# Waits, zero transfers and the order of tile pairs in the first half of a two-layer decoder kernel

**Trace summary.** One profiled execution on the slowest core, in us unless ns is written; L12 is line 12 of the kernel. 1 busy time (PEld: TensorE's weight loads), 2 busy tenths in 40 slices (PEclk: granted clock), 3 DMA queues, 4 the chain that ended last, 5 costly groups with the idle time before them and its releaser, 6 DMA issues. The chain is left out here.

```text
span 1970.5 us, 25248 instructions
## 1 busy us (share of the span) xinstructions
PE 1596.6 (81%) x7536; PEld 1349.5 (68%) x7536; DVE 1161.5 (59%) x2159; ACT 872.2 (44%) x1723; POOL 834.5 (42%) x607
## 2 busy tenths in 40 slices
PE   6789999959796965444498989989899899889887
PEld 5568878848685844333377768767777687677776
DVE  3254564544444557677977778678686886852110
ACT  2232432424242435564465555646556556632221
POOL 1011121111211224657858567486585775860000
PEclk9889999979898986676798999989999899999998
DMA  6720000020302012332230100110001001000000
GB/s 244 305 88 14 3 11 14 3 75 4 91 3 64 12 52 81 110 108 62 89 116 28 26 16 18 23 27 20 21 21 25 21 13 27 23 15 0 1 6 6
DMA packets 72918, 92.92 MB, mean 47 GB/s; under 512 B 38476, under 2 KB 51840, under 8 KB 71440
## 3 DMA queue, kind: packets, MB, share of 16 engines
q1 hardware_dynamic: 67856, 68.92, 12.2%
q10 hardware_dynamic: 3456, 18.95, 2.4%
q0 software_dynamic: 1536, 4.21, 0.7%
HBM read 63.93 MB, written 28.11 MB: 47 GB/s over the span
## 5 line engine op out<-in xcount | busy, mean ns | idle before, releaser
L291 PE MATMUL psum<-h,sb_f_h 128*128 128x256 f32 x2048 | 458.0, 384 | 19.1 <-DVE xmlp_p L395 7.0
L291 PEld LDWEIGHTS psum<-h,sb_f_h 128*128 128x128 f32 x2048 | 392.2, 193 | 75.9 <-ACT h L1809 9.1
L1062 POOL TENSOR_TENSOR hc<-hs,cs 128x1024 f32<-128x1024 f32 x128 | 301.4, 2354 | 209.6 <-DVE hs L1393 190.2
L1393 DVE TENSOR_TENSOR_SCAN hs<-hs,h_carry,psum 128x256 f32<-128x256 f32 x512 | 340.6, 728 | 56.8 <-ACT hs L1771 42.5
L1067 POOL TENSOR_TENSOR y<-y,hc 128x1024 f32<-128x1024 f32 x128 | 301.0, 2352 | 22.1 <-issue 22.1
L1771 ACT ACTIVATE hs<-dt,sb_v_alog 128x256 f32<-128x256 f32 x512 | 216.1, 496 | 8.6 <-POOL hc L1062 5.4
L1802 ACT ACTIVATE h<-psum,sb_v_s 128x256 f32<-128x256 f32 x128 | 53.5, 469 | 266.6 <-PE psum L291 265.9
L1386 DVE TENSOR_TENSOR psum<-wdt,psum 128x1024 f32<-128x1024 f32 x128 | 156.5, 1222 | 13.0 <-PE psum L2261 3.0
L291 PE MATMUL psum<-xmlp_xT,sb_f_w 128*128 128x256 f32 x512 | 123.1, 405 | 9.3 <-ACTq L280 8.1
L291 PEld LDWEIGHTS psum<-xmlp_xT,sb_f_w 128*128 128x128 f32 x512 | 103.9, 204 | 27.4 <-ACT xmlp_xT L274 7.2
L291 PE MATMUL psum<-attnffn_xT,sb_a_Wk 128*128 128x256 f32 x256 | 65.8, 403 | 25.0 <-PEq L129 16.1
(11 more groups left out here) (264 smaller groups left out, 2994.6 us busy)
## 6 DMA issues: line engine op xcount, KB each, us to landing
rows_dram<-xg ACTq DMA_DIRECT2D x24, 771.0 KB, 10.2
cs<-c_dram SPq DMA_DIRECT2D x64, 256.0 KB, 3.4
we<-in_e_W SPq DMA_DIRECT2D x32, 384.0 KB, 3.5
sb_f_h<-in_f_h SPq DMA_DIRECT2D x16, 512.0 KB, 6.2
xg<-rows_dram SPq DMA_DIRECT2D x32, 128.5 KB, 2.9
rows_dram<-xo SPq DMA_DIRECT2D x32, 128.0 KB, 3.5
sb_f_w<-in_f_w SPq DMA_DIRECT2D x3, 1024.0 KB, 8.2
x_in<-in_x SPq DMA_DIRECT2D x8, 256.0 KB, 2.9
```

What stands on the lines that cost most here:

```text
L291: last = pe.matmul(ps[:, j * CH:(j + 1) * CH], w[:, k, m * P:(m + 1) * P], rhs[:, k, :], start=k == 0, stop=k == kt - 1)
L1062: SM["hc"].by(pool.tensor_tensor(out=hc[:], in0=hs[:, n % HS], in1=cs[:, k % 2, n % 2].unsqueeze(1).to_broadcast([P, KI, CH]), op=ALU.mult))
L1393: ins = dve.tensor_tensor_scan(h[:, j, :], h[:, j, :], b_n[:, j, :], h_carry[:, j, n:n + 1], ALU.mult, ALU.add)
```

**Starting point.**

| what | value |
|---|---|
| median of 3 runs | 1973.4 us (1971.51 to 1977.86) |
| the profiled execution's own time | 1972.22 us |
| its span in the trace | 1970.5 us |
| TensorE matmul busy | 1596.6 us (81%) |
| VectorE, ScalarE, GpSimd busy | 1161.5 us, 872.2 us, 834.5 us |
| granted TensorE clock, whole span | 0.909 of full speed |
| TensorE busy in 0 to 50, 50 to 100 and 100 to 150 us | 33.11, 35.47 and 41.16 us of 50 |
| TensorE busy in 200 to 400 us | 190.13 us of 200 |
| TensorE busy in 400 to 450, 500 to 550, 600 to 650 us | 29.94, 37.33, 33.52 us of 50 |
| the 24 zero transfers | 771 KB each, 18.95 MB with their queue |

**Reference program.**

```python
def layer_0(x, ctx):
    # L0_attn: gated linear attention, then an FFN, both with their own residual
    y = layernorm(x, g1, b1)
    q, k, v, g = y @ Wq + bq, y @ Wk + bk, y @ Wv + bv, sigmoid(y @ Wg + bg)
    state_t = decay * state_{t-1} + k_t * v_t          # along the 1024 tokens
    x2 = x + (g * q * state * DH ** -0.5) @ Wo + bo
    a = x2 + gelu(layernorm(x2, g2, b2) @ W1 + b1) @ W2 + b2
    x = norm(x + a)
    # L0_xattn: softmax attention, 16 heads of 16, keys and values from ctx
    x = norm(x + xattn(x, ctx, ctx))
    # L0_ffn: eight experts, the best one per token
    sel, rw = argmax(x @ gate_w.T), sigmoid(max(x @ gate_w.T))
    x = norm(x + expert[sel](x * rw))
    return x                                            # layer 1 follows: scan, xattn, MLP
```

**Modification.**

- Zeros: the source is a memset view of the expert weights' tile (`we`) in place of the rows' tile (`xg`). The first batch's region is filled by 6 transfers of 1.58 MB (ScalarE, two at a time), the second batch's by 8 of 1.18 MB (SyncE, two in each of iterations 1 to 4). Before, 24 of 771 KB were issued ahead of the first loop.
- GpSimd waits for the first batch's zeros at its scatter, no longer ahead of the loop.
- The second context's keys and values are made behind the first norm's transposes (`begin(1)`), not behind the first FFN.
- The input of chunk `it + 2` is asked for ahead of the last tile pair of an iteration, and the first such input ahead of the table; the two residual sums of a chunk are made at the end of the iteration before.
- The wait for the scattered rows moves from ahead of the FFN's residual to behind it (first loop), or to the next iteration's write of `x_2` (later iterations).
- The wait for all banks of the tile pairs' ring moves into the last iteration, behind its first products.
- The first pair of an iteration takes its place later on every engine, and the ring's plan with it.

The diff, without unchanged lines that only stand between:

```diff
@@ -500,8 +500,8 @@
 ...
         x_dram = t["x"].rearrange("b (t p) d -> (b t) p d", p=P)
-        rows_v = rows_dram.rearrange("(p n) w -> p (n w)", p=P)
-        FILLS = BATCH * REGION // P // (EPI * TT)
+        rows_v = rows_dram.rearrange("(b p n) w -> b p (n w)", b=BATCH, p=P)
+        FILLS, FILL_1 = 6, 2 * CPB
         out_v = out.rearrange("b (t p) d -> (b t) p d", p=P)
 ...
@@ -572,6 +572,7 @@
 ...
             we = alloc(la, "we", [P, EPI, TT, 3 * EPW])
+            zeros = we[:].rearrange("p a b n -> p (a b n)")[:, 0:REGION // P // FILLS * ROW]
             xs = alloc(la, "xs", [P, TT, D])
 ...
@@ -596,7 +597,7 @@
 ...
             table = alloc(la, "table", [1, 2, SLOTS], mybir.dt.int32)
-            s_zeros, s_filled, s_sent, s_kept_pos = (sem(n) for n in ("fill_zeros", "rows_filled", "rows_sent", "pos_kept"))
+            s_filled, s_filled_1, s_sent, s_kept_pos = (sem(n) for n in ("rows_filled", "rows_filled_1", "rows_sent", "pos_kept"))
             s_e_in, s_sorted = [sem(f"pair_in_{i}") for i in range(EPI)], [sem(f"pair_out_{i}") for i in range(EPI)]
 ...
@@ -612,10 +613,11 @@
 ...
                 plan = [("xTq", "act", 1), ("xq", "act", 1)]
-                plan += [(f"s{i}_{h}", "dve", 2) for i in range(TT) for h in range(2)] + e[0][0:1]
-                plan += [(f"pT0_{g}", "act", 1) for g in range(3)] + [("pv0", "act", 1)]
-                plan += [(f"pT1_{g}", "act", 1) for g in range(3)] + e[0][1:2] + [("pv1", "act", 1), ("ao", "dve", 1)] + e[0][2:3]
-                plan += e[1][0:1] + [("xTe", "act", 1)] + e[1][1:2] + [("lg", "dve", 1)] + e[2][0:1] + e[1][2:3]
+                plan += [(f"s{i}_{h}", "dve", 2) for i in range(TT) for h in range(2)]
+                plan += [(f"pT0_{g}", "act", 1) for g in range(3)] + e[0][0:1] + [("pv0", "act", 1)]
+                plan += [(f"pT1_{g}", "act", 1) for g in range(3)] + [("pv1", "act", 1), ("ao", "dve", 1)]
+                plan += e[0][1:2] + e[1][0:1] + e[0][2:3]
+                plan += [("xTe", "act", 1)] + e[1][1:2] + [("lg", "dve", 1)] + e[2][0:1] + e[1][2:3]
                 plan += [("rk", "dve", 1)] + e[2][1:3]
 ...
@@ -791,23 +793,32 @@
 ...
                 load_kv(sp, 0, s_kv)
+                def fill_1(k):
+                    n = REGION // P // FILL_1 * ROW
+                    sp.dma_start(rows_v[1, :, bass.ds(sp.snap(k * n), n)], zeros[:, 0:n]).then_inc(s_filled_1, 16)
 ...
                     keep_pos(it - 1)
+                    for i in range(2):
+                        fill_1(2 * it - 2 + i)
+                chunk_in(CPB + 2)
+                sp.wait_ge(s_filled_1, FILL_1 * 16)
                 table_made(0)
 ...
                 for it in range(CPB + 1, NCH):
-                    if it + 1 < NCH:
-                        chunk_in(it + 1)
                     X.s["oaT"].wait(sp, it - 1, 1)
 ...
                     for q in range(q0, min(q0 + EPI, PAIRS)):
+                        if q == q0 + EPI - 1 and it + 2 < NCH:
+                            chunk_in(it + 2)
                         tiles_out(q)
 ...
@@ -944,7 +955,7 @@
 ...
                 pool.memset(zero[:], 0.0)
-                pool.memset(xg[:], 0.0)
+                pool.memset(zeros, 0.0)
                 for e in range(NE):
 ...
@@ -986,10 +997,12 @@
 ...
-                def scatter(c):
+                def scatter(c, filled=None):
 ...
                     X.s["sig"].wait(pool, c, 1)
+                    if filled:
+                        pool.wait_ge(*filled)
                     index(pos_f)
 ...
@@ -1000,22 +1013,23 @@
 ...
-                def turn(it, nxt, pairs):
+                def turn(it, nxt, pairs, filled=None):
                     c = it - 1
-                    attn_residuals(it)
                     if nxt:
 ...
                     X.ln_pool(pool, c, 1)
+                    F.ln_pool(pool, it, 1)
+                    ffn_residual(it)
                     for q in pairs[0:1]:
                         pair_norm(q)
-                    F.ln_pool(pool, it, 1)
-                    ffn_residual(it)
                     for q in pairs[1:2]:
                         pair_norm(q)
-                    scatter(c)
+                    scatter(c, filled)
                     F.ln_pool(pool, it, 2)
+                    if nxt:
+                        attn_residuals(it + 1)
                     for q in pairs[2:3]:
 ...
@@ -1025,9 +1039,10 @@
 ...
                 F.ln_pool(pool, 0, 2)
-                pool.wait_ge(s_filled, FILLS * 16)
+                attn_residuals(1)
                 with pool.Fori(1, CPB + 1) as it:
-                    turn(it, True, [])
+                    turn(it, True, [], (s_filled, FILLS * 16))
+                pool.wait_ge(s_filled_1, FILL_1 * 16)
                 with pool.Fori(CPB + 1, CPB + 3) as it:
 ...
@@ -1290,13 +1305,15 @@
 ...
                     linear_attention(it, 3)
+                    if pairs:
+                        dve.wait_ge(s_sent, c * (TT * 16))
+                    X.residual_ln(dve, c, "ao", x_1, 1, x_2[:, :, 0:D])
                     for q in pairs[0:1]:
                         pair_hidden(q, "0", c)
-                    X.residual_ln(dve, c, "ao", x_1, 1, x_2[:, :, 0:D])
+                    attention_out(it)
                     for q in pairs[0:1]:
 ...
                         pair_norm(q, "0")
-                    attention_out(it)
                     for q in pairs[1:2]:
 ...
@@ -1308,8 +1325,9 @@
 ...
                         pair_hidden(q, "2", c)
-                    dve.wait_ge(s_sent, c * (TT * 16) + TT * 16)
                     ffn_out(it)
+                    if not pairs:
+                        dve.wait_ge(s_sent, c * (TT * 16) + TT * 16)
                     for q in pairs[2:3]:
 ...
@@ -1317,9 +1335,10 @@
 ...
                 F.ring = ring_f
-                for j in range(1, NP):
-                    linear_attention(0, j)
+                linear_attention(0, 1)
+                linear_attention(0, 2)
                 begin(1)
+                linear_attention(0, 3)
                 attention_out(0)
 ...
@@ -1637,33 +1657,33 @@
 ...
+                    n = REGION // P // FILLS * ROW
                     for k in ks:
-                        act.dma_start(rows_v[:, k * EPI * TT * ROW:(k + 1) * EPI * TT * ROW], xg[:].rearrange("p a b n -> p (a b n)")
-                                      ).then_inc(s_filled, 16)
+                        act.dma_start(rows_v[0, :, k * n:(k + 1) * n], zeros).then_inc(s_filled, 16)
 ...
                     X.query_act(act, c)
-                    for q in pairs[0:1]:
-                        pair_rows(q)
                     keys_gates(it, 2)
 ...
                     X.exp_act(act, c, 1, 1)
+                    keys_gates(it, 3)
+                    for q in pairs[0:1]:
+                        pair_rows(q)
+                    X.move_act(act, c, 0)
                     for q in pairs[0:1]:
                         pair_moved(q, "0", c)
-                    keys_gates(it, 3)
-                    X.move_act(act, c, 0)
                     X.mixed_act(act, c, 0)
                     X.move_act(act, c, 1)
-                    for q in pairs[0:1]:
-                        pair_gate(q, "0", c)
                     X.mixed_act(act, c, 1)
 ...
                         begin(it + 1)
+                    for q in pairs[0:1]:
+                        pair_gate(q, "0", c)
                     for q in pairs[1:2]:
 ...
@@ -1689,13 +1709,14 @@
 ...
                 act.wait_ge(s_const, 1)
-                fill(range(0, FILLS // 2))
                 begin(1)
+                context.keep_act(act, 1)
                 keys_gates(1, 0)
+                fill(range(0, 2))
                 ffn_begin(0)
+                fill(range(2, 4))
                 ffn_hidden(0)
-                context.keep_act(act, 1)
-                fill(range(FILLS // 2, FILLS))
+                fill(range(4, FILLS))
                 with act.Fori(1, CPB + 1) as it:
 ...
@@ -2113,9 +2134,12 @@
 ...
-                def turn(it, nxt, pairs):
+                def turn(it, nxt, pairs, ring_before=None):
                     c = it - 1
                     qkvg(it, 1, "kgv")
+                    if ring_before is not None:
+                        ring_before.finish(pe)
+                        X.ring.start(pe)
                     cross_begin(c)
 ...
@@ -2125,26 +2149,25 @@
 ...
                     qkvg(it, 2, "vq")
-                    qkvg(it, 3, "k")
+                    qkvg(it, 3, "kg")
+                    X.turn_pe(pe, c, 0)
+                    qkvg(it, 3, "v")
                     for q in pairs[0:1]:
                         pair_turned(q, "0", c)
-                    qkvg(it, 3, "g")
-                    X.turn_pe(pe, c, 0)
-                    qkvg(it, 3, "v")
                     X.mix_pe(pe, c, 0)
                     X.turn_pe(pe, c, 1)
-                    for q in pairs[0:1]:
-                        pair_in(q, "0", c)
                     qkvg(it, 3, "q")
 ...
```

(10 more changed lines are left out.)

**Effect.** The edit saved 3.4% of the run time.

The changed kernel takes 1907.57 us (median of 4 runs, 1900.17 to 1911.97) beside 1973.51 us for the kernel before (median of 4); the ratio is 0.9663, 95% interval 0.9640 to 0.9686. The profiled execution took 1909.62 us, its span is 1907.9 us, TensorE is busy for 1589.3 us (83%), and the granted clock is 0.921.

The account below looks back on a forecast made before the run. TensorE was taken to bound the stretch, its gaps being what can be won: 18 + 17 + 8 + 13 + 10 = 66 us, less 6 us for collisions, so 1973 less 60 is 1913 us, range 1893 to 1940.

Parts of the forecast that it names:

- the start: Before the first loop: removing TensorE's waits of 8.8 and 5.8 us, plus 4 us for slowed matmuls, gives 18 us.
- the ring's wait: At the tile pairs' ring: TensorE's one 14.3 us wait for the whole ring, spread over the next uses, gives back 13 us.
- The late input: Turn into the loop with tile pairs: input asked for ahead of the tiles gives 17 us, next iteration 8 us.
- The scatter's wait: Ahead of the FFN's residual: the wait for scattered rows holds TensorE, also a little in each first-loop iteration; 10 us.
- The collision of zeros and scatter: First loop: zeros run beside the scatter; with new waits from the first pair's later place, 6 us against the gain.
- The way to end slower: Zeros delay scatter and input in four iterations, late pair stalls three: 12 us each, 84 against 66, 1991 us; slower 0.03.
- The first tile pair's later place: In the second loop: could put new waits there, part of the 6 us set against the gain.

**Why the prediction was right, and which of its terms were not.**

The forecast was 1913 us with a range of 1893 to 1940 us, from 66 us of removed gaps of TensorE less 6 us of new collisions. The time is 1907.6 us. The main cause is the one forecast: TensorE's matmuls stayed as they were, and most of its waits behind transfers in the first half went. Up to the last chunk's query product, where the first half ends, the traces differ by 66.5 us. TensorE runs 2,910 matmuls there in both, and its idle time falls from 116.5 to 63.2 us, which is 53.3 us of the 66.5. The other 13.2 us are matmuls that run faster: they keep TensorE busy for 582.0 us before and 568.8 us after, at a mean granted clock of 0.93 and 0.98 of full speed. The forecast allowed 4 us for slow matmuls and took nearly all else from idle time. The second half, where only one wait of VectorE was added, was 3.9 us longer in the profiled execution, which is within what it varies by. That the sum came so near is in part luck: the start was forecast 10 us too low and the ring's wait 8 us too high. The terms one by one:

- **The start, 18 us forecast, about 28 us measured.** It gained 30.4 us up to the second chunk, of which about 2 us, an estimate from the loop's iterations, belong to the moved scatter wait of the first iteration. The forecast took TensorE's two waits, 8.8 us until the second context's keys and values were stored and 5.8 us until the first attention's values were loaded, and 4 us for slow matmuls. It left out that the next input was queued behind the late loads of the values, so that VectorE waited 9.7 us for it. And it allowed little for TensorE's clock: the granted clock was 0.80 of full speed from 90 to 115 us and 0.85 from there to 150 us, behind these gaps, while after the change it is 1.00 from 60 to 130 us; the eight matmuls of the first score product take 4.47 us behind a gap of 5.75 us, at a granted clock of 0.50, and 2.24 us at full speed after the change. How the 30 us divide among these was not measured. Neither the early context nor the split of the zeros does it alone: with the context made late again the start was 18.0 us longer, and with all zeros (the transfers that clear the region of the routed rows) ahead of the loop again 18.6 us longer, so without either one only 12 us of the 30 us are left. With the late context, TensorE waited 6.3 us for its store even beside half the zeros; with the early context and all the zeros, it waited 17.9 us for the values, whose loads ran beside them. A kernel with both put back was not run.
- **The late input, 17 and 8 us forecast, 15.0 and 5.6 us measured** by asking for it late again. The forecast was that the input for the next chunk, queued behind the transfers of expert tiles, held VectorE and through it the scores. The mechanism was right; the second size was too high because VectorE still waits 2.1 us for that input after the change, and the scores, which still stand 6.4 us, also wait for VectorE's own order.
- **The ring's wait, 13 us forecast, 4.9 us measured.** In proportion this was the term most wrong: the whole 14.3 us that TensorE waited for all PSUM banks of the tile pairs was put down to the place of that wait. With the wait put back ahead of the last iteration TensorE stood 9.6 us there, and the iteration was only 4.9 us longer, since another wait of 3.9 us stands at the new place. The other 4.7 us of the 14.3 us were gone already. In the trace before, TensorE went on 0.6 us after VectorE had finished the last pair's norm, which stood behind a wait of 8.9 us for the scatter; in the kernel with the ring's wait put back VectorE has no wait for the scatter there. So that part was most likely the scatter's; it was not tested apart from the pairs' new order.
- **The scatter's wait, 10 us forecast, about 16 us as an estimate, and far more beside the zeros.** The forecast was that VectorE, which waited ahead of the FFN's residual until the routed rows were scattered, held TensorE. Without zeros in the loop, an iteration takes 72.4 us with the wait ahead of the residual (the kernel before) and 70.3 us with it behind; four of these 2 us, and the 4.9 and 2.5 us that putting the wait back cost in the two iterations with tile pairs, make 16 us. The 2 us are uncertain by about 1 us. With the zeros in the loop, putting the wait back cost 7.1 us an iteration, and the kernel took 1947.35 us. The wait's new place is thus what the zeros' new place depends on.
- **The collision of zeros and scatter, part of the 6 us held against the gain.** It happened as feared: beside the zeros the scatter lands in 9.1 us instead of 3.9 us. But by then little waits for it: VectorE stands 3.1 us for it in the whole loop, in two waits, and the three iterations were 0.7 to 3.3 us longer in five kernels than without zeros in the loop. The input, which was feared for as well, held VectorE nowhere in the changed kernel's loop. The way to end slower, 12 us in each of seven iterations, needed a wait that the same change had moved; with that wait put back, the loss was 7 us in each loop iteration.
- **The first tile pair's later place** was feared to cost something. With the old place put back the kernel took 1899.37 us, ratio 0.9638 (0.9597 to 0.9679) against 0.9663 (0.9640 to 0.9686): it neither costs nor gives anything that can be told apart.

In the two iterations with three tile pairs, the losses of the parts put back one by one (input, scatter's wait, ring's wait, first pair) add up to 20.5 and 13.3 us, against the 21.4 and 12.7 us that the change gained there, so the parts that were not put back alone matter little in that stretch. Two rows carry the start's late input and the ring's older cause, both of the kernel before: VectorE's waits from 110 to 165 us, and its timeline from 590 to 665 us.

```profile
DVE attnffn_in_stats L225 <- DMA x_in<-in_x: 9.7, 1, 9.7
```

```profile
608.93 0.69 DVE L257 TENSOR_TENSOR attnffn_r<-psum,x_b 128x512 f32<-128x512 f32 x1 [8.92 <-DMA rows_dram<-x,pos_i]
...
616.05 0.99 DVE L239 TENSOR_SCALAR xo<-psum,experts_mv,experts_rstd 128x256 f32<-128x256 f32 x2 [1.40 <-POOL experts_rstd L252]
```

The lines of the transfer view from 100 to 400 us tell of the scatter, first before and then after (KB don't apply; the last number is the median us from issue to landing):

```profile
rows_dram<-x,pos_i POOLq DMA_INDIRECT x8, 3.9
```

```profile
rows_dram<-we SPq DMA_DIRECT2D x8, 1156.5 KB, 8.2
...
rows_dram<-x,pos_i POOLq DMA_INDIRECT x8, 9.1
```

VectorE's waits from 100 to 640 us, after, show what still waits for it in the loop:

```profile
DVE kv L1176 <- DMA rows_dram<-x,pos_i: 3.1, 2, 1.7
```

The Trainium skill, page "DMA: Bandwidth & Descriptors", section "Queues, rings and completion order", says that each transfer engine goes round between the queues that have work for it, a packet at a time. The trace agrees in kind: the scatter, on a queue of its own, still lands 5.2 us later while the zeros run on another.

**What to carry to other kernels.**

Here, moving a bulk transfer out of a crowded start into a loop was nearly free because nothing in the loop waited early for a small transfer that starts at the same time: with such a wait left in place an iteration took 78.6 us instead of 71.4 us. Look for that wait first and move it behind the work that doesn't need it. A gap is booked on the wait that ended last, and behind it may stand another: ask what is left of it once each other part of the change is in. Of the 14.3 us booked on the ring, 9.6 us were left once the other parts were in, and moving the ring's wait won 4.9 us. In a queue that is served in order, an input that is wanted soon goes ahead of bulk that is wanted later, even where each transfer by itself is short.

**What the runs showed of the hardware that was not expected.**

Small loads suffered from bulk already at their issue: the twelve loads of the values (0.1 to 9.6 KB each) held SyncE's queue for 10.5 us when the zeros were nearly through, for 25.2 us beside 9.5 MB of zeros and for 31.8 us beside 19 MB, though the loads and the zeros are issued from different engines. They suffered again behind it: beside the 19 MB, the values came 18 us after the last issue, and a 256 KB input took 18.0 us to land instead of 2.8 us. And the second half, as good as unchanged, took from 1265.5 to 1277.4 us in eight profiled executions, so that differences of some microseconds between single executions mean nothing here, while the untouched stages of the first half repeat within about 3 us.
